# Row scores of an attention kernel: 32 queries of four heads as one stationary block, queries in block order

### What does this kernel compute?

```
xn = layernorm(x)                          # x: 2 x 512 tokens x 512
q = (xn @ wq_w.T + wq_b)                   # 32 heads of 16
k, v = (xn @ wk_w.T + wk_b), (xn @ wv_w.T + wv_b)      # one head of 16, shared by all
scores = einsum('bqhd,bkd->bhqk', q, k) / sqrt(16)
scores = where(causal, scores, -inf)
attn = einsum('bhqk,bkd->bqhd', softmax(scores), v)
out = x + (attn.reshape(...) @ wo_w.T + wo_b) + ffn(xn)  # ffn: ternary octonion gate, up, down; silu
```

### What was edited?

The stationary block of a row score is 32 queries of all four heads: query block j is every sixteenth column of the group's stack, whose columns are stored as (query within the block, head, block) so that the block number runs fastest. Block j sees the first 64(a + 1) keys, a = j // 2. ScalarE, VectorE and GpSimd write the parts of q in that order (q's features are reordered on the host), and ScalarE's exponent reads PSUM through a view that brings the columns back into token order. The negated maxima lie in that order already, so their turning by TensorE and its copy go; they are written to DRAM in runs of 16 elements. The split of the maxima stands one step later in VectorE's order.

```diff
-UNITS = [(1, (0, 1, 2, 3), 2), (0, (0, 1, 2, 3), 4), (2, (0, 1), 1), (2, (2, 3), 1), (3, (0, 1), 1), (3, (2, 3), 1)]
+QB = 32
+QJ = T // QB
+UNITS = [((0, 0, 0), (1, 0, 4 * QB), (2, 1, 0)), ((3, 0, 0),), ((4, 0, 0),), ((5, 0, 0),), ((6, 0, 0),), ((7, 0, 0),)]
+ONE_BANK = 4
+SPLIT_AT = 1
...
+        def by_block(tokens):
+            return tokens.rearrange("p (j q) -> p j q", j=QJ)
+        def in_order(columns):
+            return columns.rearrange("p (q j) -> p j q", j=QJ)
...
-                    sp.dma_start(
-                        qstack[r * HD:(r + 1) * HD, (g % SLOTS) * GW:(g % SLOTS + 1) * GW].rearrange("d (h t) -> d h t", h=GH),
-                        q_dram[part, (g % GB) * GH * HD:(g % GB + 1) * GH * HD, (g // GB) * T:(g // GB + 1) * T]
-                        .rearrange("(h d) t -> d h t", d=HD)).then_inc(stack_ld[g % 2], 16)
+                    sp.dma_start(qstack[r * HD:(r + 1) * HD, (g % SLOTS) * GW:(g % SLOTS + 1) * GW],
+                                 q_dram[part, g // 2, g % 2 * GH * HD:(g % 2 + 1) * GH * HD]
+                                 .rearrange("(d h) t -> d (h t)", h=GH)).then_inc(stack_ld[g % 2], 16)
...
             def load_maxima(g):
-                sp.wait_ge(mt_read, g + 1)
-                sp.dma_start(m_dram[g], mrows[:, g % 2, :]).then_inc(mrow_st[g % 2], 16)
+                sp.wait_ge(mparts_ready, g + 1)
+                sp.dma_start(m_dram[g].rearrange("r p j -> p r j"), mparts[:, g % 2]).then_inc(mrow_st[g % 2], 16)
...
-                nc.scalar.activation(qhigh[:, u, :], ps[:, Q_BANK + u % DC, :], ACT.Identity,
+                nc.scalar.activation(in_order(qhigh[:, u, :]), by_block(ps[:, Q_BANK + u % DC, :]), ACT.Identity,
                                      bias=bq_sb[:, u % DC:u % DC + 1]).then_inc(q1_ready, 1)
...
-                nc.scalar.activation(dst, ps[:, 4 + s % 2, :].rearrange("p (h q) -> p h q", h=GH), ACT.Exp,
+                nc.scalar.activation(dst, ps[:, 4 + s % 2, :].rearrange("p (h q j) -> p h j q", h=GH, q=QB), ACT.Exp,
                                      scale=float(HD) ** -0.5).then_inc(exp_ready, 1)
...
             def maxima(g, n):
...
-                nc.vector.tensor_reduce(negm[:, g % 2, heads[0]:heads[-1] + 1, t], src, axis=AX.X, op=ALU.max,
-                                        negate=True).then_inc(rows_used, 1)
+                for a, at, col in UNITS[n]:
+                    bank, keys = 4 * (g < EARLY) + 2 * (n % 2) + at, 2 * QB * (a + 1)
+                    if a < ONE_BANK:
+                        src = ps[:, bank, col:col + 2 * keys].rearrange("p (j k) -> p j k", j=2)
+                    else:
+                        src = ps[:, bank:bank + 2, 0:keys]
+                    last = nc.vector.tensor_reduce(negm[:, g % 2, 2 * a:2 * a + 2], src, axis=AX.X, op=ALU.max, negate=True)
+                last.then_inc(rows_used, 1)
...
             for k in range(NG + 1):
                 for n in range(NU):
                     if k + EARLY < NG:
                         maxima(k + EARLY, n)
-                    if n == 1 and k + 1 < NG:
-                        copy_maxima(k + 1)
+                    if n == SPLIT_AT and EARLY <= k + 1 < NG:
+                        split_maxima(k + 1)
...
-                if k + EARLY < NG:
-                    split_maxima(k + EARLY)
...
             def scores_by_row(g, n):
...
+                qs = (qstack[0:BANDS, (g % SLOTS) * GW:(g % SLOTS + 1) * GW]
+                      .rearrange("r (x j) -> r x j", j=QJ))
+                ks = kstack[0:BANDS, (g // GB) * T:(g // GB + 1) * T]
+                for a, at, col in UNITS[n]:
+                    bank, keys = 4 * (g < EARLY) + 2 * (n % 2) + at, 2 * QB * (a + 1)
+                    for odd in range(2):
+                        if a < ONE_BANK:
+                            if not odd:
+                                ends = ps[:, bank, col:col + 2 * keys].rearrange("p (j k) -> p j k", j=2)[:, :, keys - 2 * QB:keys]
+                                nc.tensor.matmul(ends, pick[:], maskq[:], start=col == 0, stop=False, skip_group_check=True)
+                            dst = ps[:, bank, col + odd * keys:col + (odd + 1) * keys]
+                        else:
+                            first = keys - (1 if odd else 2) * QB
+                            nc.tensor.matmul(ps[:, bank + odd, first:keys], pick[:], maskq[:, odd, 2 * QB - (keys - first):2 * QB],
+                                             start=True, stop=False, skip_group_check=True)
+                            dst = ps[:, bank + odd, 0:keys]
+                        j = 2 * a + odd
+                        last = nc.tensor.matmul(dst, qs[:, :, j], ks[:, 0:keys], start=False, stop=True, skip_group_check=True)
                 last.then_inc(rows_ready, 1)
...
             def scores_by_column(g, s):
...
-                qs = qstack[:, (g % SLOTS) * GW:(g % SLOTS + 1) * GW].rearrange("r (h q) -> r h q", h=GH)
-                nc.tensor.matmul(ps[:, 4 + s % 2, :].rearrange("p (h q) -> p h q", h=GH), kstack[:, at_k:at_k + P],
-                                 qs[:, :, t * P:(t + 1) * P], start=True, stop=True).then_inc(cols_ready, 1)
+                qs = (qstack[:, (g % SLOTS) * GW:(g % SLOTS + 1) * GW]
+                      .rearrange("r (x j) -> r x j", j=QJ)[:, :, t * TT:(t + 1) * TT])
+                nc.tensor.matmul(ps[:, 4 + s % 2, :].rearrange("p (x j) -> p x j", j=TT), kstack[:, at_k:at_k + P], qs,
+                                 start=True, stop=True).then_inc(cols_ready, 1)
```

More of the change, by code:

```diff
@@ L53 @@
 ROWS_AT = {10 + NU * g + n: (g, n) for g in range(EARLY) for n in range(NU)}
-MAXIMA_EARLY = {18: 0}
 BY_ACT = (2, 3)
@@ L63 @@
 DOWN_ADDED = {3 * j + a: (2 * j + b - 1, n) for j in range(NT // 2) for a, b, n in ((1, 1, 4), (3, 2, 2))}
-MAXIMA_AT = 2
 SUMS_AT = 3
@@ L157, in build @@
         ident16 = sb("ident16", [P, P], FP16)
-        identb = sb("identb", [P, P], BF16)
-        maskq = sb("maskq", [P, P], BF16)
-        negm = sb("negm", [P, 2, GH, TT])
+        pick = sb("pick", [P, P], BF16)
+        maskq = sb("maskq", [P, 2, 2 * QB], BF16)
+        negm = sb("negm", [P, 2, NB])
         mparts = sb("mparts", [P, 2, 2, GH * TT], BF16)
-        mrows = sb("mrows", [2 * GH * TT, 2, P], BF16)
         rden = sb("rden", [P, 2, NB])
         ps = ctx.enter_context(nc.psum_tensor("ps", [P, 8, 512], FP32))
-        q_dram = nc.dram_tensor("q_parts", [3, D, TOK], BF16, kind="Internal").ap()
-        m_dram = nc.dram_tensor("minus_maxima", [NG, 2 * GH * TT, P], BF16, kind="Internal").ap()
+        q_dram = nc.dram_tensor("q_parts", [3, B * DC, P, T], BF16, kind="Internal").ap()
+        m_dram = nc.dram_tensor("minus_maxima", [NG, 2, P, QJ], BF16, kind="Internal").ap()
         x_ld = [sem(f"x_ld{i}") for i in range(max(LOADED) + 1)]
@@ L195, in build @@
         rows_ready, rows_used, m1_ready, mparts_ready = sem("rows_ready"), sem("rows_used"), sem("m1_ready"), sem("mparts_ready")
-        mt_ready, mt_read, cols_ready, exp_ready = sem("mt_ready"), sem("mt_read"), sem("cols_ready"), sem("exp_ready")
+        cols_ready, exp_ready = sem("cols_ready"), sem("exp_ready")
         sel_ready, pv_ready, turned_ready, rden_ready, mean_ready, attnT_ready = (
@@ L214, in store_high @@
             def store_high(u):
-                b, m = u // DC, u % DC
                 sp.wait_ge(q1_ready, u + 1)
-                sp.dma_start(q_dram[0, m * P:(m + 1) * P, b * T:(b + 1) * T], qhigh[:, u, :]).then_inc(q_out[u], 16)
+                sp.dma_start(q_dram[0, u], qhigh[:, u, :]).then_inc(q_out[u], 16)
             def store_low(u):
-                b, m = u // DC, u % DC
                 sp.wait_ge(q2_ready, u + 1)
                 sp.wait_ge(q3_ready, u + 1)
-                sp.dma_start(q_dram[1:3, m * P:(m + 1) * P, b * T:(b + 1) * T].rearrange("r p t -> p r t"),
-                             qlow[:, u % QSLOTS]).then_inc(q_out[u], 16)
+                sp.dma_start(q_dram[1:3, u].rearrange("r p t -> p r t"), qlow[:, u % QSLOTS]).then_inc(q_out[u], 16)
             load_x(0)
@@ L242, in load_stack @@
                 for r, (part, _) in enumerate(PAIRS):
-                    sp.dma_start(
-                        qstack[r * HD:(r + 1) * HD, (g % SLOTS) * GW:(g % SLOTS + 1) * GW].rearrange("d (h t) -> d h t", h=GH),
-                        q_dram[part, (g % GB) * GH * HD:(g % GB + 1) * GH * HD, (g // GB) * T:(g // GB + 1) * T]
-                        .rearrange("(h d) t -> d h t", d=HD)).then_inc(stack_ld[g % 2], 16)
+                    sp.dma_start(qstack[r * HD:(r + 1) * HD, (g % SLOTS) * GW:(g % SLOTS + 1) * GW],
+                                 q_dram[part, g // 2, g % 2 * GH * HD:(g % 2 + 1) * GH * HD]
+                                 .rearrange("(d h) t -> d (h t)", h=GH)).then_inc(stack_ld[g % 2], 16)
             def load_maxima(g):
-                sp.wait_ge(mt_read, g + 1)
-                sp.dma_start(m_dram[g], mrows[:, g % 2, :]).then_inc(mrow_st[g % 2], 16)
```

(41 more changed lines are left out.)

### Where does the old version spend its time?

The page is one execution under the profiler, slowest core; times in us unless marked ns, Lnnn a source line. Parts: engine busy times, 40 slices in busy tenths (PEclk is TensorE's granted clock), DMA queues, the critical chain, the costliest instruction groups (busy, mean ns, idle before and its releaser), DMA issues.

```text
span 332.7 us, 5087 instructions
## 1 busy us (share of the span) xinstructions
PE 322.1 (97%) x1909; PEld 154.2 (46%) x1909; DVE 223.9 (67%) x376; ACT 162.9 (49%) x284; POOL 102.0 (31%) x137
## 2 busy tenths in 40 slices
PE   7999999998999999899999999999999999999995
PEld 2545444444554455454445445544554454434441
DVE  4679974996455765886787677767876875752114
ACT  1536278767533333664456445544655464453420
POOL 4110003848444444332223222311332232222220
PEclk9999999999999999999999999999999999999999
DMA  7951000263100000010111011101101110000003
GB/s 252 385 213 34 32 32 33 84 186 110 34 0 3 0 0 4 0 48 6 49 50 40 13 49 51 32 20 49 49 21 33 49 44 8 34 4 32 34 33 126
DMA packets 16825, 18.94 MB, mean 57 GB/s; under 512 B 3969, under 2 KB 13185, under 8 KB 16801
## 3 DMA queue, kind: packets, MB, share of 16 engines
q1 hardware_dynamic: 15984, 18.06, 16.7%
q10 hardware_dynamic: 816, 0.56, 0.5%
HBM read 13.23 MB, written 5.37 MB: 56 GB/s over the span
## 4 chain that ended last, share of the span: by engine, by line
PE 79%; DVE 10%; issue 3%; ACT 2%; DMA 2%; SPq 2%; POOL 0%; POOLq 0%; DVEq 0%; ACTq 0%
PE ps L851 16%; PE ps L882 10%; PE ps L942 10%; PE ps L909 9%; PE ps L931 9%; PE ps L785 8%; PE ps L959 6%; DVE negm L685 5%; PE ps L905 4%; PE ps L791 2%; SPq L243 2%; DMA x_sb<-x 1%; DVE xnT L715 1%; PE ps L776 1%; PE ps L868 1%
## 5 line engine op out<-in xcount | busy, mean ns | idle before, releaser
L685 DVE TENSOR_REDUCE negm<-ps 128x4 f32<-128x1024 f32 (+2 forms) x96 | 98.9, 1041 | 23.8 <-PE ps L909 23.8
L851 PE MATMUL ps<-xhl,mgu 128*128 128x512 f16 (+1 forms) x352 | 78.9, 379 | 0.0
L503 ACT ACTIVATE mgu<-ps 128x512 f32<-128x512 f32 x80 | 47.3, 597 | 43.5 <-PE ps L931 42.1
L503 ACT ACTIVATE early<-ps 128x512 f32<-128x512 f32 x80 | 47.3, 597 | 42.6 <-PE ps L931 41.2
L931 PE MATMUL ps<-raw,kstack 98*128 98x512 bf16 x160 | 59.9, 381 | 0.1
L909 PE MATMUL ps<-kstack,raw 96*128 96x256 bf16 (+3 forms) x256 | 56.2, 299 | 0.0
L882 PE MATMUL ps<-mdT,hbuf 128*128 128x512 f16 (+1 forms) x176 | 52.5, 379 | 0.0
L851 PEld LDWEIGHTS ps<-xhl,mgu 128*128 128x128 f16 (+1 forms) x352 | 34.5, 99 | 38.5 <-issue 0.6
L905 PE MATMUL ps<-maskq,identb 128*128 128x128 bf16 (+2 forms) x176 | 42.9, 244 | 1.6 <-DVE negm L685 1.3
L344 POOL TENSOR_SCALAR_AFFINE_SELECT mgu<-mgu 128x512 f32<-128x512 f32 x32 | 20.3, 635 | 65.8 <-ACT mgu L503 65.6
L344 POOL TENSOR_SCALAR_AFFINE_SELECT early<-early 128x512 f32<-128x512 f32 x32 | 20.3, 634 | 64.9 <-ACT early L503 64.7
(11 more groups left out here) (92 smaller groups left out, 305.7 us busy)
## 6 DMA issues: line engine op xcount, KB each, us to landing
raw<-q_parts SPq DMA_DIRECT2D x96, 64.0 KB, 2.3
q_parts<-hbuf SPq DMA_DIRECT2D x8, 256.0 KB, 2.3
out<-x_sb SPq DMA_DIRECT2D x8, 256.0 KB, 2.0
early<-wqT SPq DMA_DIRECT2D x1, 1024.0 KB, 7.7
x_sb<-x SPq DMA_DIRECT2D x2, 512.0 KB, 12.2
wo_sb<-woT SPq DMA_DIRECT2D x1, 1024.0 KB, 16.0
q_parts<-hbuf SPq DMA_DIRECT2D x8, 128.0 KB, 1.7
raw<-wg SPq DMA_DIRECT2D x1, 680.0 KB, 9.3
```

The source lines that it names most:

```text
L503: nc.scalar.activation(dst, ps[:, 4 + s % 2, :].rearrange("p (h q) -> p h q", h=GH), ACT.Exp, scale=float(HD) ** -0.5).then_inc(exp_ready, 1)
L685: nc.vector.tensor_reduce(negm[:, g % 2, heads[0]:heads[-1] + 1, t], src, axis=AX.X, op=ALU.max, negate=True).then_inc(rows_used, 1)
L851: last = nc.tensor.matmul(ps[0:rows, bank, :], w[:, c, m * P:m * P + rows], xh[:, c, t], start=c == 0 and h == 0, stop=c == DC - 1 and h == 1)
```

### How long did it take before?

| | |
|---|---|
| median of 3 runs | 334.32 us (334.25 to 334.7) |
| the profiled execution, its own time | 334.44 us |
| its span | 332.7 us |
| granted clock | 1.00 |
| busy PE, DVE, ACT, POOL | 97%, 67%, 49%, 31% |
| chain that ended last | PE 79%, DVE 10% |

### Did it help?

New time over old: 1.014, so slower.

The changed kernel took 339.1 us (median of 4 runs, 337.47 to 340.72) beside 334.34 us before: ratio 1.014, with a 95% interval of 1.0075 to 1.0205. It is slower. The profiled execution took 340.51 us, with a span of 338.8 us and a mean granted clock of 0.985.

What follows compares the result with a forecast made beforehand. The scoring loop was taken to run at TensorE's pace (busy 49.73 of 50 us). Saving 0.42 us in each of 16 groups, 6.7 us, with about 0.5 us less waiting, led to 327.3 us, range 321 to 339.

Steps and rivals of the forecast that it cites:

- The row scores and the transpose: Scoring loop on TensorE: row scores with masks and transpose fall from about 3.07 to 2.65 us in each of 16 groups.
- the sum: TensorE time of a group's row scores afterwards: 12 x 0.056 + 2 x 0.056 + 4,480 columns / 2.4 = 2.65 us.
- VectorE's reductions: Row maxima: 6.2 us a group before, 6.0 afterwards, the 0.2 us copy gone; TensorE waits about 0.5 us less in all.
- ScalarE's exponent has room: Scoring loop: ScalarE's 0.6 us passes have room in an 11 us round even if the permuted view lengthens them.
- The strongest way to the other side: Row scores: strided reading slows weight loads 0.06 us after each short mask, 12 x 16 give back 11.5 us, time 338 us; slower 0.30.

### Why was the prediction wrong?

The forecast was 327.3 us, faster; measured were 339.1 us, slower. The main cause, stated outright: the change makes ScalarE and GpSimd write the parts of q at every sixteenth 2-byte element, which makes a ScalarE pass 2,457 instead of 687 ns and a GpSimd pass 2,406 instead of 1,259 ns, and this delays the first row score, in the gate and up stage, by 11.5 us (104.4 instead of 92.9). With only those writes and reads put back into contiguous order, the changed kernel took 327.05 us; with only them added to the kernel before, that one took 347.26 us instead of 334.48.

- **The row scores and the transpose save 0.42 us of TensorE a group, 6.7 us in all.** Right in size. With the writes in order the whole change gained 7.4 us, for a forecast of 7.0. From the first to the last matmul of the weighted sums the kernel before took 172.4 us and the changed one 165.6, 6.8 us less, 1.0 of it less waiting. By the starts of matmuls a group's row scores take about 2.75 us where about 3.1 us were needed, and the transpose is gone. That the sum fits so well is partly luck, because errors cancel inside. A mask of 64 or 32 columns costs 0.03 us and not the 0.055 us charged, and the transpose that went had held TensorE 0.16 us and not 0.056: together an estimated 0.3 us a group better than the sum. The strided views, which it priced at nothing, cost 0.03 us more in each of eight row products and 0.014 us in each of ten column scores, an estimated 0.4 us a group worse.
- **VectorE's reductions, 6.2 us a group to 6.0, so about 0.5 us less waiting.** The sizes held (1,220 ns for 1,024 elements, 411 for 256). From 160 to 300 us TensorE idled 0.25 us where it had idled 1.27. But at the start of the loop the new first unit with its three reductions lets TensorE wait 1.52 us at one point, where two waits of 0.59 us stood before.
- **ScalarE's exponent has room even if the permuted view lengthens it.** The view did not lengthen it: 597 ns before and after. Reading PSUM at a step of four 4-byte elements was free.
- **The strongest way to the other side: slow reading of the strided stationary block, 11.5 us.** The time named with it, 338 us, is near the measured one by coincidence; the mechanism is real but half the size, and not the cause of the loss. The loads did grow, from 98 to 146 ns, which costs 0.03 us and not 0.06 in each product behind a short mask; with contiguous operands and the slow writes kept, the kernel took 333.71 us, 5.4 us less than the change, and its row scores began no earlier (105.9 us against 104.4).
- **What the sum left out.** This is the step that failed: the prediction weighed the strided views only where they are read, in the scoring stages, and held the gate and up stage to be full TensorE time that the change leaves alone. The same view was in the diff on the writing side, in the q projection and in the gate and up stage. That writing stood in the sum at nothing; it cost 12 us. The stage had no room for it: the kernel before already had a wait of 1.12 us for VectorE's expansion there, ScalarE's steps, with 0.62 us for the second part of q, came every 3.3 us against a block's 3.45 us (72.49 to 75.82 us), and from 60 to 70 us, where TensorE was busy all 10 us, VectorE was busy 9.90, ScalarE 7.23 and GpSimd 6.54. TensorE's own busy share does not tell this; theirs do.

How the slow writes reach TensorE was then shown by two runs. With only ScalarE's writes in order, the time stayed at 339.94 us. VectorE's expansion of the down weights (into `md`), whose result TensorE waits for, as it does for `hid`, VectorE's product behind it, is held up for as long as GpSimd's 2.4 us passes run. It took 1,265 ns an instruction in the mean, 0.79 us for four in GpSimd's pause and 6.15 us for four beside it. An expansion started beside a GpSimd pass ended 0.06 us after that pass (86.04 us after 85.98). With only GpSimd in order the expansion fell to 315 ns and the time to 334.75 us, and then ScalarE, with 4.5 us of work for each 3.45 us of TensorE, held the stage.

The Trainium skill, "SBUF — State Buffer", section "SBUF: two separate sides", says that VectorE in a two-port mode and GpSimd share one pair of ports as an exclusive lock, held for a whole instruction. No run shows which mode the expansion ran in, but if it was a two-port one, the traces agree with that rule.

Part of the delay is clock. After TensorE's idle stretch from 81.3 to 86.4 us its granted clock stood at 0.50, the 1.2 GHz level, from 87 to 90 us, where it is 1.00 in the kernel before:

```profile
88.00:89.00 1.00, 1.00 (x4) 0.38 (x3) 0.00 (x0) 1.00 (x3) 1.00 (x2) 0.50 0.00 0
```

A block of 16 matmuls took 4.88 instead of 3.62 us, and with the transposes ahead of it that is about 1.7 of the 11.5 us. A second fall, to 0.65 and 0.67 between 150 and 160 us, follows the wait of 1.52 us at the start of the loop. This one does not come from the writes: with them in order the wait was 1.53 us, and the clock behind it 0.50 from 141 to 144 us. The executions of the changed kernel differ with the clock: 337.5 and 337.7 us at a mean of 0.994, 340.5 and 340.7 us at 0.985 and 0.980.

### What carries over to other kernels?

A layout that is cheap to read has to be written by someone. Price a permuted view on the writing side too, with the engine's element size and step, and in every stage that writes it, also where the stage seems to belong wholly to another engine. A stage in which TensorE never idles may have no room at all; sum up what each other engine does per block of matmuls and compare it with the block before adding work to it. Here VectorE's 9.90 busy us of 10 was the sign. And where GpSimd gets slower, look at VectorE beside it: putting one slow engine back in order can bring nothing while the other still holds the chain.

### What did the runs show of the hardware?

- ScalarE writing 512 bf16 elements a partition at a step of 16 elements: 2,457 ns from PSUM and 2,407 ns from SBUF, against 687 and 622 ns contiguous. Reading 512 fp32 elements of PSUM at a step of four, written contiguously: 597 ns, as contiguous.
- GpSimd's subtraction with the strided view on one input and the output: 2,406 ns against 1,259. VectorE with it on one bf16 input: 1,138 ns against 749.
- A weight load of 128 bf16 columns at a step of 16: 146 ns against 98. Behind a mask of 64 or 32 columns that made 0.03 us more between the starts of matmuls, behind one of 128 columns, with products of 128 to 256 columns, 0.005 us or less. A moving operand in runs of four columns: about 20 ns more in the recorded duration of a 512-column matmul, and 0.014 us more to the next start.
- A 64- or 32-column matmul ahead of such a load held TensorE 0.03 us; with 128 columns it was 0.055 us.
- VectorE's 170-column fp16 instruction with a scalar from SBUF took some 200 ns in GpSimd's pause (0.79 us for four) and up to 1.5 us on average beside it (6.15 us for four). Single ones ended 0.06 us after the GpSimd instruction beside them.
- VectorE's fp32-to-fp16 instruction over 1,360 columns with two inputs from SBUF (`early<-raw,thr,early`) took 2,119 ns in the changed kernel and 1,632 with GpSimd's passes in order, with ScalarE's writes still strided.
